# Group statistics by sums on ScalarE and TensorE, one time-step matmul for all directions, and GpSimd weighing 20 of 48 units

## The diff under test

- The statistics for a group norm came from `bn_stats` and `bn_aggr` on VectorE, with two small matmuls over the groups. Now the sum of a channel comes out of the instruction that makes the image (`accum_out` of VectorE's add; for the first norm a copy on ScalarE), one matmul gives the group mean, ScalarE squares the image less the mean with `accum_out`, and a second matmul gives the variance.
- The time step took two matmuls for each half tile, one for each order of the image. Now a DMA puts the six rank rows of one order beside those of the other (`dt`), and one matmul takes both.
- The two PSUM banks `mp` and `ma` are two halves of one tile `mm`. Abs, the last sum of the softplus, GELU and the add behind it each take one instruction of 1024 columns where they took two of 512.
- GpSimd weighs 20 units of a sample where it weighed 22. Units 23 and 47 go to VectorE.
- Many slots of `AT` move by 1 to 4.

```diff
 def pool_weighs(u):
-    return u % 2 == 1 and u % 24 != 11
+    return u % 2 == 1 and u % 12 != 11
...
-        ma = ctx.enter_context(nc.psum_tensor("ma", [128, HALF], F32))
-        mp = ctx.enter_context(nc.psum_tensor("mp", [128, HALF], F32))
+        mm = ctx.enter_context(nc.psum_tensor("mm", [128, L], F32))
+        mp, ma = mm[:, 0:HALF], mm[:, HALF:L]
...
+                if s == AT["sync"]["dt"]:
+                    passed_step(prea, b, "xt1")
+                    for n in range(2):
+                        at = 64 * n + 2 * STATES
+                        sp.dma_start(xb[at + RANK + 1:at + 2 * RANK + 1, 0, :], xb[at:at + RANK, 1, :]
+                                     ).then_inc(dt_in, 16)
...
-                job(bank, steps, b, f"ga{n}", [(t[0:C, 0:2], gmean[:, :], sm[:, n - 1, 12:14])], [(vsteps, f"d{n}")])
+                job(bank, steps, b, f"ga{n}", [(t[0:C, 0:1], gmean[:, :], sm[:, n - 1, SUM0 + h:SUM0 + h + 1])
+                                               for h in range(parts)], [(asteps, f"mg{n}")])
...
-                job(bank, steps, b, f"dt{j}{h}", [(t[:, :], dtw[:, j, f, :], xb[:, f, HALF * h:HALF * (h + 1)])
-                                                  for f in range(2)], [(vsteps, f"dl{j}{h}")])
+                job(bank, steps, b, f"dt{j}{h}", [(t[:, :], dtw[:, j, :], xb[:, 0, HALF * h:HALF * (h + 1)])],
+                    [(vsteps, f"dl{j}")])
...
                             wait_step(pe, prea, b, "xt1")
+                            wait(pe, dt_in, b * 32 + 32)
                             low_rank("pa"[h], prep, prev, b, j, h)
...
+            def squares(steps, psteps, b, n, bank, dst, src):
                 v = sm[:, n - 1, :]
+                wait_step(act, psteps, b, f"ga{n}")
+                nc.scalar.activation(v[:, NEGMEAN:NEGMEAN + 1], bank[0:C, 0:1], ACT.Copy, scale=-1.0).then_inc(steps.sem, 1)
+                wait_step(act, steps, b, f"mg{n}")
+                nc.scalar.activation(dst, src, ACT.Square, bias=v[:, NEGMEAN:NEGMEAN + 1],
+                                     accum_out=v[:, SQUARES:SQUARES + 1]).then_inc(steps.sem, 1)
...
+                if s == at["su1"]:
+                    wait(act, x_in, b * 16 + 16)
+                    wait_step(act, prep, b - 1, "cv1")
+                    nc.scalar.activation(xpad[:, 1:1 + HH, 1:1 + WW], hw(xin[:, :]), ACT.Copy,
+                                         accum_out=sm[:, 0, SUM0:SUM0 + 1]).then_inc(prea.sem, 1)
...
-            def stats(steps, b, n, img):
-                v = sm[:, n - 1, :]
-                for h in range(2):
-                    V.bn_stats(v[:, 6 * h:6 * h + 6], img[:, HALF * h:HALF * (h + 1)]).then_inc(steps.sem, 1)
-                dve.drain()
-                V.bn_aggr(v[:, 12:14], v[:, 0:12]).then_inc(steps.sem, 1)
+            def add_and_sum(out, bank, add, n, h):
+                return V.scalar_tensor_tensor(out, bank, 1.0, add, ALU.mult, ALU.add,
+                                              accum_out=sm[:, n - 1, SUM0 + h:SUM0 + h + 1])
...
-                V.scalar_tensor_tensor(d, t[:, :], 0.0, d, ALU.max, ALU.add).then_inc(steps.sem, 1)
+                V.scalar_tensor_tensor(delta[:, j, :], mm[:, :], 0.0, delta[:, j, :], ALU.max, ALU.add).then_inc(steps.sem, 1)
```

More of the change, by code:

```diff
@@ L50, in wait_step, with gn_v, gn_a @@
     wait(eng, steps.sem, steps.value(b, name))
[L53 to L65, removed]
+def gn_v(n):
+    return [f"{s}{n}" for s in ("n1", "n2", "n3", "nb")]
+def gn_a(n):
+    return [f"{s}{n}" for s in ("mg", "sq", "ln", "ex")]
+SOFT = ("ab", "ee", "el")
+PRE_V = gn_v(1) + ["pa", "po", "r1", "rr", "cv0", "cv1"] + gn_v(2) + ["s1", "b1", "dl0", "dl1"]
+PRE_A = (["su1"] + gn_a(1) + ["xp", "er", "wl", "w0", "w1"] + gn_a(2) + ["xs0", "xs1", "xs2", "xf0", "xf1", "xs3",
+         "xt0", "xt1", "xd"] + [f"{s}{j}" for j in range(2) for s in SOFT])
 PRE_G = ["du0", "du1"]
@@ L68 @@
          "dt00", "dt01", "dt10", "dt11"]
-LATE_V = ["dl20", "dl21"]
+LATE_V = ["dl2"]
 LATE_A = [f"{s}2" for s in SOFT]
@@ L72 @@
 LATE_P = ["dt20", "dt21"]
-POST_V = (["cb0", "cb1"] + gn(3) + [f"m{h}{n}" for h in range(2) for n in range(4)] + ["x30", "x31"] + gn(4))
-POST_A = ["ln3", "ex3", "xw", "mz0", "mz1", "ge0", "ge1", "ln4", "ex4", "x4", "c0", "c1"]
+POST_V = ["cb0", "cb1"] + gn_v(3) + [f"m{h}{n}" for h in range(2) for n in range(4)] + ["x3"] + gn_v(4)
+POST_A = gn_a(3) + ["xw", "mz0", "mz1", "ge"] + gn_a(4) + ["x4", "c0", "c1"]
 POST_P = ["cb0", "cb1", "ga3", "gb3", "l0", "l1", "ga4", "gb4", "c0", "c1"]
 SLOTS = 2 * UNITS
-AT = {'sync': {'in': 46, 'x3': 56, 'x1': 50, 'u0': 64, 'bc': 72, 'u1': 78, 'u2': 82}, 'pe': {'dt20': 0, 'dt21': 1, 'ga1': 6, 'gb1': 8, 'cb0': 10, 'cb1': 12, 'r': 14, 'ga3': 18, 'w0': 19, 'gb3': 22, 'w1': 23, 'cv0': 33, 'l0': 40, 'l1': 43, 'cv1': 48, 'ga4': 49, 'gb4': 50, 'ga2': 54, 'gb2': 55, 'c0': 54, 'c1': 56, 'xf0': 61, 'xf1': 64, 'xt0': 67, 'xt1': 68, 'dt00': 71, 'dt01': 73, 'dt10': 80, 'dt11': 84}, 'act': {'z20': 0, 'z21': 2, 'sp20': 3, 'sp21': 4, 'rt1': 8, 'xp': 11, 'er': 16, 'wl': 19, 'w0': 24, 'rt3': 28, 'xw': 33, 'mz0': 35, 'w1': 28, 'mz1': 37, 'ge': 45, 'rt4': 51, 'x4': 54, 'c0': 55, 'rt2': 58, 'c1': 58, 'xs0': 60, 'xs1': 61, 'xs2': 63, 'xf0': 64, 'xf1': 65, 'xs3': 66, 'xt0': 69, 'xt1': 70, 'xd': 73, 'z00': 77, 'z01': 78, 'sp00': 80, 'sp01': 81, 'z10': 82, 'z11': 87, 'sp10': 88, 'sp11': 90}, 'pool': {'du2': 18, 'du0': 82, 'du1': 95}, 'dve': {'st1': 4, 'dl20': 6, 'dl21': 6, 'sp1': 8, 've1': 9, 'nm1': 10, 'cb0': 13, 'cb1': 17, 'st3': 18, 'wl': 18, 'sp3': 19, 've3': 28, 'nm3': 31, 'm0': 35, 'm1': 39, 'cv0': 42, 'x3': 46, 'st4': 47, 'sp4': 49, 'cv1': 54, 've4': 51, 'st2': 55, 'nm4': 52, 'sp2': 56, 've2': 58, 'nm2': 60, 'dl00': 78, 'dl01': 79, 'dl10': 90, 'dl11': 92}}
@@ L147, in layers_0_to_2 @@
         r2 = sb("r2", [128, 2 * L])
-        sm = sb("sm", [C, 4, 28])
+        sm = sb("sm", [C, 4, 16])
         po = sb("po", [C, 1])
@@ L157, in layers_0_to_2 @@
         x24 = xmax[0:C3, :]
+        SUM0, SUM1, NEGMEAN, SQUARES, LOG, ROOT, NEWTON1, NEWTON2, RSTD, SHIFT, LIFT, LIFTED, PLAIN = range(13)
         decay = [ctx.enter_context(nc.psum_tensor(f"decay{j}", [128, L], F32)) for j in range(DECAY_RING)]
         ypsum = ctx.enter_context(nc.psum_tensor("ypsum", [128, L], F32))
-        ma = ctx.enter_context(nc.psum_tensor("ma", [128, HALF], F32))
-        mp = ctx.enter_context(nc.psum_tensor("mp", [128, HALF], F32))
+        mm = ctx.enter_context(nc.psum_tensor("mm", [128, L], F32))
+        mp, ma = mm[:, 0:HALF], mm[:, HALF:L]
         consts_in, weights_in, setup_v, setup_a = (sem(n) for n in ("consts_in", "weights_in", "setup_v", "setup_a"))
         setup_w = sem("setup_w")
-        x_in, bc_out = sem("x_in"), sem("bc_out")
+        x_in, bc_out, dt_in = sem("x_in"), sem("bc_out"), sem("dt_in")
         u_in = [sem(f"u_in{j}") for j in range(NBLK)]
@@ L185, in layers_0_to_2 @@
                    (selj, "selj"), (l2w, "l2w"), (c1w, "c1w")]
-        SETUP_V = 13
+        SETUP_V = 14
         SETUP_A = 3
@@ L447, in post @@
                         wait(pe, setup_w, 1)
-                        wait_step(pe, pov, b, "m13")
-                        t = (ma, mp)[h]
-                        job("ap"[h], pop, b, f"l{h}",
+                        wait_step(pe, pov, b, f"m{h}3")
+                        t = (mp, ma)[h]
+                        job("pa"[h], pop, b, f"l{h}",
                             [(t[0:C, :], l2w[:, 0, :], xwrap[:, 2 + ROWS * h:2 + ROWS * (h + 1), 2:2 + WW]),
-                             (t[0:C, :], l2w[:, 1, :], xmax[:, HALF * h:HALF * (h + 1)])], [(pov, f"x3{h}")])
+                             (t[0:C, :], l2w[:, 1, :], xmax[:, HALF * h:HALF * (h + 1)])], [(pov, "x3")])
                 if s == at["ga4"]:
-                    group_mean("a", pop, pov, b, 4)
+                    group_mean("a", pop, pov, "x3", 1, poa, b, 4)
                 if s == at["gb4"]:
-                    group_variance("a", pop, pov, b, 4)
+                    group_variance("a", pop, poa, pov, b, 4)
                 for h in range(2):
@@ L526, in root @@
+            def root(steps, psteps, b, n, bank):
+                v = sm[:, n - 1, :]
+                wait_step(act, psteps, b, f"gb{n}")
+                nc.scalar.activation(v[:, LOG:LOG + 1], bank[0:C, 0:1], ACT.Ln, bias=eps).then_inc(steps.sem, 1)
                 wait_step(act, steps, b, f"ln{n}")
-                nc.scalar.activation(v[:, 19:20], v[:, 18:19], ACT.Exp, scale=-0.5).then_inc(steps.sem, 1)
+                nc.scalar.activation(v[:, ROOT:ROOT + 1], v[:, LOG:LOG + 1], ACT.Exp, scale=-0.5).then_inc(steps.sem, 1)
@@ L529, in normalise, with magnitude @@
             def normalise(n, dst, src):
                 v = sm[:, n - 1, :]
-                return nc.scalar.activation(dst, src, ACT.Identity, scale=v[:, 22:23], bias=v[:, 23:24])
+                return nc.scalar.activation(dst, src, ACT.Identity, scale=v[:, RSTD:RSTD + 1],
+                                            bias=v[:, SHIFT:SHIFT + 1])
```

(136 more changed lines are left out.)

80 lines of the change are left out of this document (31 added, 49 removed).

## The computation

```python
# layer 0: 3x3 convolution, weights mixed per sample from 8 experts
routing = sigmoid(mean(x, (2, 3)) @ routing_w.T + routing_b)
w = (routing @ expert_weight).reshape(B, O, C, 3, 3)
# layer 1: selective scan over four directions k of the image, 16 states n, channel d
dts, Bs, Cs = split(einsum('bkdl,kcd->bkcl', xs, x_proj_weight), [R, R + N], axis=2)
delta = softplus(einsum('bkrl,kdr->bkdl', dts, dt_projs_weight) + bias)
h = exp(delta * A) * h + (delta * u) * B        # along l
y = sum_n(h * C) + xs * Ds
# layer 2: max over shifted images, 1x1 convolution, batch norm, GELU
# layer 3: 1x1 to 24 channels, fractional Fourier and Fourier branches, 1x1 back
```

## Baseline

| | |
|---|---|
| time, median of 3 runs | 6049.55 us (6035.68 to 6049.97) |
| time of the profiled execution, and its span | 6041.98 us, 6040.1 us |
| mean granted TensorE clock | 0.927 |
| busy share of the span: POOL, DVE, PE, ACT | 90%, 89%, 86%, 52% |
| DMA moved | 677.27 MB, mean 112 GB/s |

### Its profile

One profiled execution on the slowest core, in us unless ns is written; L12 is line 12 of the kernel. 1 busy time (PEld: TensorE's weight loads), 2 busy tenths in 40 slices (PEclk: granted clock), 3 DMA queues, 4 the chain that ended last, 5 costly groups with the idle time before them and its releaser, 6 DMA issues. The chain is left out here.

```text
span 6040.1 us, 56211 instructions
## 1 busy us (share of the span) xinstructions
PE 5216.1 (86%) x11680; PEld 2146.5 (36%) x11680; DVE 5352.6 (89%) x4799; ACT 3157.4 (52%) x3575; POOL 5419.5 (90%) x2346
## 2 busy tenths in 40 slices
PE   6889988898889988898898888988998888887558
PEld 2333333333333333333333333333333333332123
DVE  4899999999999999999999999999999999998363
ACT  3555555555555555555555555555555555554220
POOL 4999999999999999999999999999999999999000
PEclk8999999999999999999999999999999999998775
DMA  4454444444544444445434444455354444452107
GB/s 112 118 132 107 111 112 124 120 107 107 132 116 101 116 122 119 112 108 126 122 98 122 114 118 118 103 125 126 96 121 113 119 122 105 118 131 59 45 18 191
DMA packets 287196, 677.27 MB, mean 112 GB/s; under 512 B 126261, under 2 KB 126677, under 8 KB 284597
## 3 DMA queue, kind: packets, MB, share of 16 engines
q1 hardware_dynamic: 283316, 662.14, 44.7%
q10 hardware_dynamic: 3584, 12.58, 0.7%
HBM read 575.86 MB, written 48.23 MB: 103 GB/s over the span
## 5 line engine op out<-in xcount | busy, mean ns | idle before, releaser
L733 POOL TENSOR_TENSOR state<-du,bt 128x1024 f32<-128x1024 f32 x1536 | 3594.2, 2364 | 43.4 <-PE ypsum L476 42.3
L476 PE MATMUL ypsum<-state,ident 128*128 128x512 f32 x6144 | 2969.6, 622 | 270.0 <-POOL state L741 168.4
L690 ACT ACTIVATE decay<-delta,aneg 128x1024 f32<-128x1024 f32 x1536 | 1704.3, 1113 | 1388.1 <-DVE state L964 1027.5
L958 DVE TENSOR_TENSOR_SCAN decay<-decay,state 128x1024 f32<-128x1024 f32 x832 | 1901.0, 2285 | 73.9 <-ACT decay L690 50.3
L476 PEld LDWEIGHTS ypsum<-state,ident 128*128 128x128 f32 x6144 | 1193.6, 199 | 1804.0 <-issue 1435.3
L741 POOL TENSOR_TENSOR state<-state,ct 128x1024 f32<-128x1024 f32 x704 | 1662.8, 2362 | 51.9 <-DVE state L958 50.4
L958 DVE TENSOR_TENSOR_SCAN state<-decay,state 128x1024 f32<-128x1024 f32 x704 | 1604.4, 2279 | 24.8 <-ACT decay L690 24.0
L964 DVE TENSOR_TENSOR state<-decay,ct 128x1024 f32<-128x1024 f32 x832 | 1015.3, 1220 | 63.2 <-DMA ct<-bc_d 2.5
L364 PE MATMUL mp<-xpad,r 96*96 96x512 f32 x1152 | 533.5, 596 | 3.0 <-DVE x L923 1.4
L364 PE MATMUL ma<-yn,selj 128*96 128x512 f32 x768 | 340.2, 592 | 3.2 <-ACT yn L631 2.1
L471 PE MATMUL ypsum<-yn,ident 128*128 128x512 f32 x384 | 232.4, 737 | 104.5 <-ACT yn L631 103.0
(11 more groups left out here) (177 smaller groups left out, 3595.7 us busy)
## 6 DMA issues: line engine op xcount, KB each, us to landing
bt<-bc_d SPq DMA_DIRECT2D x2048, 128.0 KB, 2.9
ct<-bc_d SPq DMA_DIRECT2D x2048, 128.0 KB, 4.4
du<-r SPq DMA_DIRECT2D x192, 128.0 KB, 2.4
bc_d<-r SPq DMA_DIRECT2D x64, 256.0 KB, 3.0
xin<-in_x SPq DMA_DIRECT2D x33, 384.0 KB, 3.9
du<-xrev SPq DMA_DIRECT2D x96, 128.0 KB, 2.4
du<-xwrap SPq DMA_DIRECT2D x96, 128.0 KB, 2.4
x3d<-x SPq DMA_DIRECT2D x32, 384.0 KB, 3.9
```

The lines of the kernel that those rows point to most:

```text
L476: last = nc.tensor.matmul(ypsum[:, HALF * h:HALF * (h + 1)], ident[:, :], state[u % STATE_RING][:, HALF * h:HALF * (h + 1)], start=(m == 0 ...
L690: nc.scalar.activation(decay[u % DECAY_RING][:, :], delta[:, j, :], ACT.Exp, scale=aneg[:, j, n:n + 1]).then_inc(exp_done, 1)
L733: nc.gpsimd.tensor_tensor(state[u % STATE_RING][:, :], du[:, j, :], bt[m][:, :], ALU.mult).then_inc(dbu_done, 1)
L958: V.tensor_tensor_scan(h if pool_weighs(u) else d, d, h, 0.0, ALU.mult, ALU.add).then_inc(scan_done, 1)
```

## Expected

The prediction took GpSimd to bound the kernel: 4.6 us less a sample over 31 samples, 143 us, less about 15 us given back to new idle time, start and end unchanged, made 5,920 us, range 5,870 to 5,985 us.

## Timing with the edit

The edit hardly moved the run time (+0.25%).

The changed kernel took 6057.15 us (median of 10 runs, 6054.09 to 6064.47) where the kernel before took 6043.76 us (10 runs, 6034.95 to 6052.11). The ratio is 1.0025, with a 95% interval of 1.0016 to 1.0035: slower by a quarter of a per cent, where 5,920 us had been forecast.

The account below looks back on a forecast made before the run.

Parts of the forecast that it names:

- GpSimd therefore sets the pace: In the steady stretch of the sample loop, GpSimd, busy 98.2% against VectorE's 93.7%, was taken to bound the time.
- the main term of the sum: GpSimd weighs 20 units instead of 22: 4.6 us less a sample, times 31 samples, 143 us.
- VectorE's load: VectorE gains 2.4 us of weighing, loses 5.4 and about 3.5 us: from 160.6 to about 154.5 us, under GpSimd's 164.
- GpSimd's own busy time: GpSimd would have 4.6 us less work a sample, with two instructions fewer, ending at 164 us.
- The 0.5 us a sample: New GpSimd idle time, as VectorE weighs units 22 to 24 in a row and ScalarE's passes fall between decays; 15 us.
- ScalarE's new passes: Five passes and four short copies add some 7 us a sample; ScalarE can hold them, but each can delay a decay.
- The DMA of the rank rows: It lies on the way to the time step, with some slots of slack before the softplus; no size given.
- TensorE's relief: TensorE was to lose six matmuls of 0.6 us.
- strongest counter-case: TensorE stalls on rank rows and ScalarE's passes hold up decays, together 5 us a sample: about 6,060 us; slower 0.03.

## Afterwards

### Why the prediction was wrong

The forecast was a gain of some 130 us, from 6,050 to 5,920 us. The kernel became 13 us slower, because two units of weighing moved from GpSimd to VectorE: with GpSimd weighing 22 units again and the rest of the change kept, it took 6009.40 us, 47.8 us less than the changed kernel, and with the count alone changed in the kernel before it took 6156.26 us, 112.6 us more. A unit is one of the 48 tiles that the scan of a sample is cut into, and weighing is the product of its scan with `ct`. "The stretch" is 1500 to 3250 us of a trace, some ten samples of the loop.

- **"GpSimd therefore sets the pace" is the step that failed.** From it came the main term of the sum, 4.6 us less GpSimd work in each of 31 samples, 143 us. It was read from one number, GpSimd busy for 98.2% of the stretch. But VectorE, at 93.7%, had little slack either: its other 6% were mostly waits for decays and fillers. With two of GpSimd's products cut to 64 of 1,024 columns and VectorE left alone, the kernel before went from 6047.20 to 6033.23 us. The term put at 143 us measured 14. GpSimd's idle time took the rest, 31.1 to 69.8 us in the stretch. That run relieved GpSimd at units 23 and 47 only, the two that the change takes from it; what relief at another place is worth no run shows.
- **VectorE's load was priced by its busy time, and its place was left out.** Two weighings of 1.22 us were added and 3.5 + 5.4 us of statistics taken away, so VectorE seemed to be relieved of 6 us a sample (these terms make 6.5, or 154.1 us, where the prediction wrote 154.5). Its busy time fell by 4.5: 160.6 to 156.1 us. But its idle time rose from 10.9 to 16.0 us a sample, which is more than the busy time fell. One of the weighings, that of unit 47, lay at the worst point of the row, right before the jump back of the loop.
- **The jump back of the loop was not seen at all.** With the scan of unit 47 as VectorE's last instruction, the jump shows as a gap of 1.3 us on average; behind the weighing of unit 47, which waits for that scan, as one of 4.0 us. There are 14 jumps. With unit 45 handed over in place of 47, and so the same work on all engines, the changed kernel took 6025.77 us, 31.4 us less. That is two thirds of what the two units cost in the changed kernel. The other 16 us would be the rest of the two weighings, 2.4 us a sample on VectorE, most of which found room. In the trace of the changed kernel a packet of 8,192 bytes on the DMA queue named "instruction" starts 2.4 to 2.5 us before the scan that ends the gap, at each of the 14 jumps and at no other start of a sample; the trace does not say for which engine. The section "Instruction fetch mechanics" of the Trainium skill's page "Runtime: NRT & Kernel Launch" says that a taken branch whose target is not in the window held forces a fetch before execution goes on; the gap of 3.8 us at the jump, with no wait behind it in the trace, and the packet in it agree with that.
- **GpSimd's own busy time held.** It went from 168.4 to 164.2 us a sample, as forecast. The 0.5 us a sample that the prediction gave back to new idle time of GpSimd measured 4.9.
- **The rest of the change did help**, by 34 us with 22 units on GpSimd: 6009.40 against 6043.62 us. The prediction's sum put it at nothing. ScalarE's new passes cost little: with all four square passes cut to 64 columns the changed kernel took 18.6 us less, 0.6 us a sample, for about 3.2 us of work. The DMA of the rank rows never held TensorE for long, 8.6 us in the whole stretch. TensorE's relief had been put at six matmuls of 0.6 us; each of them shows as two records of that length, and this group fell from 131.9 to 64.4 us in the stretch, 6.6 us a sample.
- **The prediction's strongest counter-case named a stall of TensorE**, on the rank rows. A larger stall, up to 11.5 us, came at another place: the first group-mean matmul, whose bank is freed only by the joined last sum of the softplus. What it costs is open. With this matmul two slots later the stall did not go away but moved to the next sum of a unit (94.0 us in the stretch after 94.3), and the kernel took 6116.68 us, 59.5 us more, because ScalarE then waited for the matmul ahead of its decays.

The section "Identifying the Most-Contended Engine" of the Trainium skill's page "Perfetto Trace Analysis" takes the engine of the highest occupancy as the bottleneck, to be relieved first. The runs differ from that here: relieving the engine at 98% of about 4 us a sample brought 0.45 us a sample.

VectorE waits 65.6 us for decays in the changed kernel's stretch where it waited 20.3 before. The traces show where: over samples 5 to 28 the wait before the scan of unit 43 grew from 0.5 to 1.95 us a sample, and waits of 1.58, 0.91 and 0.63 us appeared at units 9, 4 and 29. Ahead of unit 43 stands ScalarE's pass over the two joined banks, ahead of unit 4 the square pass (with the short passes this wait is gone), ahead of unit 29 a pass that waited for TensorE. The one at unit 9 stands behind a ScalarE instruction, moved by the change from slot 16 to 14, that waits 5.4 us for the routing matmul where it waited 4.5. ScalarE, then VectorE:

```profile
1848.24 0.26 ACT L592 ACTIVATE ra<-mm,cols 128x1 f32<-128x1 f32 x1 [5.44 <-PE mm L376]
1848.40 2.15 ACT L722 ACTIVATE decay<-delta,aneg 128x1024 f32<-128x1024 f32 x2
```

```profile
1849.55 2.29 DVE L947 TENSOR_TENSOR_SCAN state<-decay,state 128x1024 f32<-128x1024 f32 x1 [1.58 <-ACT decay L722]
```

What stays open is what each of these waits costs: joining the two banks and the moved slots were not undone one by one.

### What to carry to other kernels

When several engines work in order and pass units round in rings, the busy share of the busiest one does not give the price of a microsecond: an engine at 98% and one at 94% can both be near their limit, when the second one's idle time is waits that return with every turn. Here 4 us a sample less on the first brought 14 us, and 2.4 us more on the second, with 4.6 less on the first, cost 113. Before moving work between two such engines, ask for the price of each side apart, by making the moved work nearly free on the one side while the other keeps its load; here that one run would have put the gain at 14 us instead of 143. And look at what stands last before a loop's jump: here a scan of 2.28 us that needs no wait on its own engine hid most of the jump, and a product of 1.22 us behind a wait exposed it.

### What the runs showed of the hardware

- The jump back of the loop cost VectorE 3.9 to 4.0 us of idle time, on average over its 14 jumps, in the four kernels where it follows a product of 1.22 us that waits for the scan before it, and 1.2 to 1.8 us in the four where it follows a scan of 2.28 us.
- An instruction with a summed output leaves a second one behind it: 79 ns on VectorE, 183 to 188 ns on ScalarE. On VectorE the main instruction stayed near its length: 673 and 669 ns for add and sum over 96 x 512, 681 and 657 ns for the plain adds in their place.
- One VectorE instruction over 128 x 1024 in place of two over 128 x 512 took 1,221 ns in place of 683 + 679 ns.
- A ScalarE pass over 64 columns still took 350 ns where one over 1,024 took 1,150.
